# Turning the quantised hidden rows of six of eight sequences with transposing DMAs instead of TensorE

**Trace summary.** The page is one execution under the profiler, slowest core; times in us unless marked ns, Lnnn a source line. Parts: engine busy times, 40 slices in busy tenths (PEclk is TensorE's granted clock), DMA queues, the critical chain, the costliest instruction groups (busy, mean ns, idle before and its releaser), DMA issues.

```text
span 117.1 us, 2111 instructions; the slowest of 8 cores (114.3 to 117.1 us)
## 1 busy us (share of the span) xinstructions
PE 101.5 (87%) x675; PEld 74.1 (63%) x675; DVE 90.2 (77%) x242; ACT 95.8 (82%) x185; POOL 54.1 (46%) x97
## 2 busy tenths in 40 slices
PE   0806998999699999999999899898887899998990
PEld 0706886584363878449777547355655598997880
DVE  1515914294599998898999899999999999998141
ACT  0992339999999998993998998989999999996540
POOL 7807571000000275879696921764426749450700
PEclk9999999999999999999999999999999999999999
DMA  2979995100000000000000000000000000002222
GB/s 30 197 210 284 311 343 122 10 0 5 2 3 2 3 9 0 0 0 3 0 0 0 0 6 3 0 0 0 6 0 0 0 0 3 0 16 79 90 90 90
DMA packets 7186, 5.60 MB, mean 48 GB/s; under 512 B 2680, under 2 KB 6904, under 8 KB 7176
## 3 DMA queue, kind: packets, MB, share of 16 engines
q1 hardware_dynamic: 7072, 5.43, 16.1%
q10 hardware_dynamic: 104, 0.05, 0.5%
HBM read 4.39 MB, written 1.05 MB: 46 GB/s over the span
## 4 chain that ended last, share of the span: by engine, by line
PE 37%; DVE 31%; ACT 13%; DMA 6%; POOL 5%; issue 5%; ACTq 1%; DVEq 0%; POOLq 0%
ACT q_heads L793 7%; DMA hid<-in_fgate_w 6%; PE score L479 6%; PE bank L493 6%; DVE hid L1423 6%; PE bank L564 5%; DVE hid L1430 3%; PE bank L581 3%; PE bank L403 3%; DVE mx L1437 3%; DVE cmat L1315 3%; ACT qk L760 3%; DVE xn L1412 2%; PE hidden L527 2%; PE score L389 2%
## 5 line engine op out<-in xcount | busy, mean ns | idle before, releaser
L493 PEld LDWEIGHTS bank<-vals,cmat 128*128 128x128 f32 x128 | 15.3, 192 | 1.3 <-issue 0.5
L1103 POOL TENSOR_SCALAR ve<-mv 128x1 f32<-128x1 f32 (+2 forms) x14 | 3.0, 217 | 27.2 <-DVE mv L1359 24.4
L479 PE MATMUL score<-q_heads,qk 128*128 128x512 f32 x32 | 15.6, 603 | 0.0
L493 PE MATMUL bank<-vals,cmat 128*128 128x33 f32 x128 | 15.2, 273 | 0.0
L793 ACT ACTIVATE q_heads<-qk 32x256 f32<-32x256 f32 x32 | 13.2, 412 | 0.4
L527 PE MATMUL hidden<-xt,w1t 128*128 128x256 f16 (+1 forms) x64 | 11.5, 312 | 1.8 <-DVE hid L1430 1.1
L1158 POOL TENSOR_SCALAR tok<-tok,q 128x1024 f32<-128x1024 f32 x8 | 8.9, 1120 | 8.4 <-DVE q L1448 8.4
L1315 DVE SCALAR_TENSOR_TENSOR cmat<-score,decay 128x512 f32<-128x512 f32 x16 | 10.8, 683 | 2.1 <-ACT decay L844 1.8
L1104 POOL TENSOR_TENSOR rs<-ve,half_neg 128x1 f32<-128x1 f32 (+2 forms) x14 | 11.7, 834 | 1.2
L1153 POOL TENSOR_TENSOR hid<-hid,right 128x254 f32<-128x254 f32 (+1 forms) x9 | 7.2, 803 | 10.0 <-DVE hid L1423 10.0
L903 ACT ACTIVATE hq<-bank 128x512 f16<-128x512 f32 x16 | 9.3, 611 | 3.1 <-PE bank L564 3.0
(11 more groups left out here) (154 smaller groups left out, 259.6 us busy)
## 6 DMA issues: line engine op xcount, KB each, us to landing
x_in<-in_x SPq DMA_DIRECT2D x2, 512.0 KB, 9.5
ctx_rows<-in_ctx SPq DMA_DIRECT2D x2, 512.0 KB, 10.9
hid<-in_w SPq DMA_DIRECT2D x1, 1024.0 KB, 14.8
hid<-in_w SPq DMA_DIRECT2D x2, 512.0 KB, 12.7
out<-mid SPq DMA_DIRECT2D x2, 256.0 KB, 2.2
out<-mid SPq DMA_DIRECT2D x4, 128.0 KB, 1.7
keys<-parts SPq DMA_DIRECT2D x18, 2.0 KB
ln_row<-in_ln_scale SPq DMA_DIRECT2D x1, 128.0 KB, 7.1
```

The source lines that it names most:

```text
L479: pe.matmul(b_score[:, c, :], qk[:, i, KC + c, :], q_heads[:, i % RING, c].rearrange("p r s -> p (r s)"), start=True, stop=True).then_inc( ...
L493: mm = pe.matmul(b_cell[:, CELL * h:CELL * (h + 1)], cmat[:, i % 2, h // HALF, h % HALF, :], vals[:, i, h, :], start=True, stop=True)
```

**Starting point.**

- device time, median of the runs: 118.07 us
- profiled execution, span of the slowest core: 117.1 us
- spans of the eight cores: 114.3 to 117.1 us
- granted TensorE clock: 1.000 on every core
- TensorE busy: 101.5 us (87%), 675 matmuls
- ScalarE busy: 95.8 us (82%)
- VectorE busy: 90.2 us (77%)
- GpSimd busy: 54.1 us (46%)
- `turn_back` matmuls, 64: 9.0 us
- copies of `turn_back` into `hq`, 16: 9.3 us

**Reference program.**

```python
def act_quant(x):
    scale = 127.0 / jnp.clip(jnp.max(jnp.abs(x), axis=-1, keepdims=True), 1e-05)
    return jnp.clip(jnp.round(x * scale), -128, 127) / scale

# bit_linear(x, w): act_quant(x) @ weight_quant(w).T, weights rounded to -1, 0, 1 times a scale

def _L0_ffn_ref(x, w1, conv_w, conv_b, w2):
    h = bit_linear(x, w1)                                # 256 -> 1024 channels
    h = depthwise_conv1d(h.transpose(0, 2, 1), conv_w, conv_b)   # 3 taps along the tokens
    h = h.transpose(0, 2, 1)
    h = jax.nn.silu(h)
    return bit_linear(h, w2)                             # 1024 -> 256 channels

x = x + _L0_xattn_ref(_layernorm(x), ctx_1024, ctx_1024, ...)
x = x + _L0_ffn_ref(_layernorm(x), ...)
```

**Modification.** For sequences 0 to 5 ScalarE subtracts the rounding constant in the token layout and writes the whole numbers in fp16 into `whole`, which lies over `ctx_rows`, one instruction of 1024 columns for a sequence. SyncE then issues one transposing DMA for the sequence, from `whole` into the eight chunks of `hq`, and `ffn_out` waits for its landing. The TensorE transposes and PSUM copies of these sequences go. Sequences 6 and 7 stay as they were. A slot of `tok` may be overwritten once its whole numbers are written.

```diff
+        whole = ctx_rows[:].rearrange("p b d -> p (b d)").bitcast(F16).rearrange("p (i n) -> p i n", i=SEQS)
+        TURNED = 6
@@ SyncE, ahead of the stores
+            for n in range(TURNED):
+                sp.wait_ge(whole_ready, n + 1)
+                if n >= SEQS:
+                    sp.wait_ge(ffn_psum, n - SEQS + 1)
+                sp.dma_start_transpose(hq[:, :, n % SEQS * S:(n % SEQS + 1) * S],
+                                       whole[:, n % SEQS, :]).then_inc(hq_turned[n], 16)
@@ TensorE, ffn_out
-                pe.wait_ge(hq_ready, 2 * n + 2)
+                if n < TURNED:
+                    pe.wait_ge(hq_turned[n], 16)
+                else:
+                    pe.wait_ge(hq_ready, 2 * (n - TURNED) + 2)
@@ TensorE, the order (all turn_back of 0 to 5 removed)
             hidden(2, 0)
-            turn_back(0, 0)
             hidden(2, 1)
-            turn_back(0, 1)
             turn_hidden(5, 0)
-            turn_back(1, 0)
-            turn_back(1, 1)
             hidden(2, 2)
...
             turn_hidden(6, 0)
-            turn_back(2, 0)
             turn_hidden(7, 0)
             hidden(2, 7)
-            turn_back(2, 1)
-            turn_back(3, 0)
             ffn_out(1)
-            turn_back(3, 1)
             turn_hidden(6, 1)
-            turn_back(4, 0)
             turn_hidden(7, 1)
             ffn_out(2)
             ffn_out(3)
-            turn_back(4, 1)
-            turn_back(5, 0)
-            turn_back(5, 1)
             ffn_out(4)
             turn_back(6, 0)
             turn_back(6, 1)
@@ ScalarE
-                    act.wait_ge(back_psum, 2 * (i - SEQS) + 2)
+                    act.wait_ge(whole_ready, i - SEQS + 1)
+            def whole_numbers(n):
+
+                act.wait_ge(pool_quantised, n + 1)
+                if n >= SEQS:
+                    act.wait_ge(hq_turned[n - SEQS], 16)
+                act.activation(whole[:, n % SEQS, :], tok[:, n % SEQS, :], ACT.Copy, bias=-MAGIC).then_inc(whole_ready, 1)
@@ ScalarE, the order (all round_back of 0 to 5 removed)
             middle_tap(2, 0)
-            round_back(0, 0)
+            whole_numbers(0)
             middle_tap(2, 1)
-            round_back(0, 1)
+            whole_numbers(1)
...
-            round_back(1, 1)
-            round_back(2, 0)
+            whole_numbers(2)
             middle_tap(2, 7)
-            round_back(2, 1)
             silu(6, 0)
-            round_back(3, 0)
+            whole_numbers(3)
             silu(7, 0)
             silu(6, 1)
-            round_back(3, 1)
             silu(7, 1)
-            round_back(4, 0)
-            round_back(4, 1)
-            round_back(5, 0)
-            round_back(5, 1)
+            whole_numbers(4)
+            whole_numbers(5)
             round_back(6, 0)
```

More of the change, by code:

```diff
@@ L262, in build_program @@
         hq_ready = sem("hq_ready")
+        whole_ready = sem("whole_ready")
+        hq_turned = [sem(f"hq_turned{n}") for n in range(TURNED)]
         ffn_psum = sem("ffn_psum")
@@ L556, in turn_back @@
                     pe.wait_ge(dve_quantised, DVE_QUANT.index(n) + 1)
-                if n:
-                    pe.wait_ge(hq_ready, 2 * n + half - 1)
+                if n > TURNED:
+                    pe.wait_ge(hq_ready, 2 * (n - TURNED) + half - 1)
+                elif half:
+                    pe.wait_ge(w_ev, 8)
+                    pe.wait_ge(xt_ready, B)
                 else:
                     pe.wait_ge(xt_ready, B)
-                    pe.wait_ge(w_ev, 8)
                 for k in range(HC // 2):
@@ L899, in round_back @@
                 i = n % SEQS
-                act.wait_ge(back_psum, 2 * n + half + 1)
+                act.wait_ge(back_psum, 2 * (n - TURNED) + half + 1)
                 if n >= SEQS:
@@ L1041, in _ @@
             silu(5, 1)
-            round_back(1, 0)
             middle_tap(2, 5)
```

**Forecast.** The tail decides: sequence 5's product waits for its DMA near 112 us, and the work behind it ends near 115.3 against 114.45 before. So 118.07 + 0.9 = 119.0 us, range 116.4 to 124.0.

**Outcome.** New time over old: 1.0263, so slower.

| | before | after |
|---|---|---|
| device time, median | 118.16 us | 121.32 us |
| ratio, 95% interval | | 1.0263 (1.0212 to 1.0313) |
| spans of the eight cores | 114.3 to 117.1 us | 117.3 to 119.3 us |
| mean granted TensorE clock | 1.000 | 0.985 to 0.986 |

A forecast was written before the change was run, and what follows sets the result against it.

The forecast's parts named there:

- its sum: Tail: last product ends near 115.3 us against 114.45 before, 0.9 us later, so 118.07 + 0.9 = 119.0 us.
- its upper end: Tail: transposing DMAs of 5 us or more run one after the other, sequence 5 landing near 115.5; range top 124.0 us.
- relieving TensorE: 96 to 104 us: VectorE and ScalarE nearly as busy, so taking TensorE work shortens it 0.2 to 0.5 us at most.
- the small term: Ahead of the tail: last Silu, ending at 106.04 us, comes about 0.5 us earlier, one transposing group ahead being gone.
- the last Silu end 0.5 us earlier: Start of the tail: the last Silu, at 106.04 us before, ends about 0.5 us earlier after the change.
- ScalarE's busy time: ScalarE: 12 copies removed, 7.3 us, and 6 subtractions added, 6.3 us; less work by only about 1 us.
- The landing: Transposing DMA added to the path: estimated 4 us, bounds 2.5 to 7, from a plain 256 KB store's 2.2 us.
- sequence 5's landing: Tail: TensorE runs in order, so sequence 5's product waits for its DMA, near 112 us at 4 us.
- The prediction's work behind the landing: TensorE after sequence 5's DMA: 0.9 + 0.9 + 0.6 + 0.9 us, including sequence 7's transposes, copy and product.

**Why the prediction's range held and its steps did not.**

The kernel went from 118.16 to 121.32 us (ratio 1.0263, 1.0212 to 1.0313). The prediction gave 119.0 us with a range of 116.4 to 124.0 and put more weight on a change within 2% (0.50) than on a slower kernel (0.42). That 121.32 us lies in the range is luck: its sum had 0.9 us of loss where 3.1 were measured, and its upper end stood for transposing DMAs of 5 us or more one behind the other, which did not come; what filled the gap was a term that it did not have, the granted clock. The main cause of the loss is in the tail. TensorE, which runs in order, stands idle for the landings of the transposing DMAs of sequences 3 and 4, which costs 1.4 us, and these waits let its granted clock fall to the lower level, which costs 1.7 us more. With both waits filled by 12 useless matmuls the mean clock stayed at 0.998 to 1.000 and the kernel took 1.0123 times the time before; with no landing to wait for in the tail it took 1.0039 times.

**That relieving TensorE would win little was right, and the sign of the small term was wrong.** The prediction said that VectorE and ScalarE are as full as TensorE from 96 to 104 us, so at most 0.2 to 0.5 us could be won, and let the last Silu end 0.5 us earlier. Instead VectorE's first maximum over the tokens of sequences 4 and 5 came 0.57 us later, counted from GpSimd's first scaling on core 0. Before, the two copies of sequence 0 (0.60 us each) stood ahead of ScalarE's Silu of sequence 4; after, one piece of 1.04 us for sequence 0 and one of 1.05 us for sequence 1 did. The delay was mostly worked off again: the last Silu and the last maximum ended only 0.13 us late. ScalarE's busy time, forecast to fall by 1 us, went from 95.8 to 95.6 us.

**The landing was estimated too long, at the wrong sequence.** The prediction took 4 us for a transposing DMA and let sequence 5's landing set the end, 0.9 us later. The traces show 3.1 to 3.2 us: 1.2 us of issue, 1.4 us of packets, 0.5 us until the increments. Sequence 5's landing was there before its product was due (110.18 against 111.26 us). TensorE waited for sequence 3 (0.85 us) and sequence 4 (2.08 us). The prediction's work behind the landing, 3.3 us, was also 0.25 us short: in the trace before, it is 3.55 us from the start of sequence 5's product to the end of the last, since sequence 6's product stands there too.

**The sum left out VectorE's order, and the wait for sequence 4.** VectorE adds the result of sequence 2 before it computes the last two scales, and that result shares its wait with sequence 3. So sequence 3's landing held back the scaling of sequences 6 and 7: the last maximum was 0.13 us late, the scalings 1.14. TensorE's product of sequence 4 also waits until VectorE has added sequence 3's result, which stands behind these scales. That alone would have let it start 1.13 to 1.14 us late; its own DMA landed a little later still and made it 1.37. So the two landings do not add up: with four sequences by DMA and the last landing on time, sequence 3's alone left 1.13 us. By these times, taking away only one of them would win at most 0.24 us ahead of the clock's part, an estimate that no run tests for sequence 4's alone.

**The clock was not in the prediction at all.** With waits of 0.85 and 2.08 us in the tail, and TensorE busy 1.90 us of the 4 from 104 to 108 us, the granted clock fell near 110 us (107.7 to 110.7 us on the eight cores) from 1.00 to 0.5, and on core 0 three groups of 8 matmuls that take 0.87 us each took 1.38, 1.71 and 1.20. With TensorE's removed work put back up to 104 us and the waits left idle, the clock fell just the same and the kernel took 1.0308 times the time before, so it is the idleness just ahead that counts. Both waits were there in each run that lost the clock on all cores; which of them is needed was not tested, and a single wait of 2.4 to 2.5 us, with four sequences by DMA, dropped it on one core of eight. The Trainium skill, TensorE: Matmul & The Clock Gate, section "Part 1: The HAM clock gate", says that the clock gate sets the array's clock by how busy TensorE has been recently, with 1.2 and 2.4 GHz as its two states. The trace agrees: 1.00 while TensorE was full, 0.5 after the two waits.

**What stays open.** A kernel with only four sequences by DMA kept its clock on seven cores of eight and still took 1.0259 times the time before, for another reason: one of the 16 increments of sequence 3's landing came 1.57 us late, with a 16 KB packet of instructions just ahead of it. Two 4-byte packets of the DMA ran only when that packet ended, 0.9 us after the data, and the last increment came 1.1 us after them instead of 0.5. Holding back the store beside it changed nothing (1.0295). Adding 40 small matmuls at the kernel's start shifted the packet and removed the delay (1.005), which made the stretch behind the first scaling 1.84 us shorter on core 0; they also raised the granted clock at the start earlier (6.50 against 15.26 us), so part of the gain is theirs and not the packet's. In the full change this packet lies at 108.5 to 111.0 us and meets no landing that is waited for. Why the increment needs 0.6 us more once the two packets have run is not shown.

**What to carry to other kernels.**

Before work is moved from a full engine to DMA, look for who waits for the landing in program order, and for what stands behind that wait on the other engines: issue, packets and increments were 3.1 us here, where each of the two copies of a sequence that they replaced took 0.6. A wait on TensorE costs twice when it lets the granted clock fall (1.4 and 1.7 us here), so put other work into the wait, even useless work, before judging the idea. When a small edit changes a time that it should not touch, look at the 16 increments of the landing, at the instruction packets and at the granted clock of the start before inventing a reason.

**What the runs showed of the hardware that was not expected.**

- A transposing DMA of 128x1024 fp16 within SBUF kept its queue for 1.23 to 1.33 us at issue and landed 3.0 to 3.7 us after it could start; two issued back to back landed 0.89 us apart (96.32 and 97.21 us on core 0 after), or 1.39 us apart in the tail.
- Where a 16 KB instruction packet runs on a DMA queue moves with the length of TensorE's program. 40 matmuls more brought it from 106.12 to 97.41 us on core 0, from 15.6 to 9.8 us behind the first scaling; 48 transposes less had moved it from 101.77 to 110.24. The Trainium skill, Runtime: NRT & Kernel Launch, section "Instruction fetch mechanics", states that instructions are refilled in blocks of 16 KiB over a DMA queue of the sequencer's own, at a cost "mostly hidden". The size agrees; where a packet met the end of a landing that TensorE waited for, it was not hidden: the landing came at 4.8 to 4.9 us instead of 3.1. Two of the DMA's 32 packets of 4 bytes ran only as the instruction packet ended, on all eight cores.
- 40 matmuls of 64 columns behind the first ten of TensorE let the granted clock rise earlier. The first 16 matmuls of the gates took 1.93 us on six of the eight cores, against 2.44 to 3.68 us on the eight cores without them; on core 0 the row at 1.00 began at 6.50 us instead of 15.26.
